# Mamba block: the skip term as a diagonal matmul, gating from PSUM, and the row scaling of two norms on ScalarE

## What was changed

A diagonal matrix of D is built once per channel block (`skip`). At the start of each half TensorE multiplies it with u into `yacc`, which starts the accumulation; the units then all add. The addition on VectorE is gone, and the gating reads `yacc` in PSUM directly, one product for each half, written over u. For both norms the subtraction of the mean and the scaling by 1/std, formerly one VectorE instruction for each of four row blocks, become a ScalarE activation with scale rstd and bias -mean\*rstd; VectorE makes that offset in one 128x4 instruction. Places in the order move as the lists at the end of each part show.

```diff
+        offs, offs2 = r.sb("offs", [P, JT]), r.sb("offs2", [P, JT])
+        skip = r.sb("skip", [P, MD, P])
...
+            def scaled_x(b, par):
+                act.wait_ge(off_ok.sem, off_ok.at(b))
+                for j in range(JT):
+                    nc.scalar.activation(x[:, j, :], x[:, j, :], ACT.Identity, bias=offs[:, j:j + 1], scale=rstd[:, j:j + 1]).then_inc(xn_ok.sem, 1)
+
+            def scaled_x1(b, par):
+                act.wait_ge(off2_ok.sem, off2_ok.at(b))
+                if before(b):
+                    act.wait_ge(h2_out.sem, h2_out.at(b - 1))
+                for j in range(JT):
+                    nc.scalar.activation(h2[:, j, :], x1[:, j, :], ACT.Identity, bias=offs2[:, j:j + 1], scale=rstd2[:, j:j + 1]).then_inc(xn2_ok.sem, 1)
...
-            periods(act, [(7, rstd_x), (15, turned)]
+            periods(act, [(7, rstd_x), (10, scaled_x), (15, turned)]
...
-                    + [(45, silu), (50, dbc_rows), (56, softplus), (114, rstd_x1), (125, turned2)], unit)
+                    + [(45, silu), (50, dbc_rows), (56, softplus), (114, rstd_x1), (117, scaled_x1), (125, turned2)], unit)
...
+            for m in range(MD):
+                nc.vector.tensor_scalar(skip[:, m, :], ident[:, :], vecs[:, 2, m:m + 1], None, ALU.mult).then_inc(ready.sem, 1)
...
-            def add_du(half):
+            def gated(half):
                 def step(b, par):
                     dve.wait_ge(acc_ok.sem, acc_ok.at(b, NS * (half + 1)))
-                    for m in (2 * half, 2 * half + 1):
-                        nc.vector.scalar_tensor_tensor(su[par][:, MD + m, :], su[par][:, MD + m, :], vecs[:, 2, m:m + 1],
-                                                       yacc[:, m % 2, :], ALU.mult, ALU.add).then_inc(yd_ok.sem, 1)
+                    nc.vector.tensor_tensor(su[par][:, MD + 2 * half:MD + 2 * half + 2, :], yacc[:, :, :],
+                                            su[par][:, 2 * half:2 * half + 2, :], ALU.mult).then_inc(z_ok.sem, 1)
                 return step
-            def gated(b, par):
-                dve.wait_ge(yd_ok.sem, yd_ok.at(b))
-                nc.vector.tensor_tensor(su[par][:, MD:, :], su[par][:, MD:, :], su[par][:, 0:MD, :], ALU.mult).then_inc(z_ok.sem, 1)
...
-            def scaled_x(b, par):
+            def offset_x(b, par):
                 dve.wait_ge(ln_rs.sem, ln_rs.at(b))
-                for j in range(JT):
-                    nc.vector.tensor_scalar(x[:, j, :], x[:, j, :], mom[:, 0, j:j + 1], rstd[:, j:j + 1],
-                                            ALU.subtract, ALU.mult).then_inc(xn_ok.sem, 1)
+                nc.vector.scalar_tensor_tensor(offs[:, :], mom[:, 0, :], -1.0, rstd[:, :], ALU.mult, ALU.mult).then_inc(off_ok.sem, 1)
...
-            periods(dve, [(4, norm_x), (9, scaled_x), (52, dt_out(0)), (54, dt_out(1)), (58, clip), (59, times_u),
-                          (82, add_du(0)), (98, add_du(1)), (99, gated), (107, residual(0)), (109, residual(1)),
-                          (111, norm_x1), (116, scaled_x1), (127, logits)], unit)
+            periods(dve, [(4, norm_x), (6, offset_x), (52, dt_out(0)), (54, dt_out(1)), (58, clip), (59, times_u),
+                          (82, gated(0)), (98, gated(1)), (107, residual(0)), (109, residual(1)),
+                          (111, norm_x1), (113, offset_x1), (127, logits)], unit)
...
-                if fresh and half:
-                    pe.wait_ge(yd_ok.sem, yd_ok.at(b, 2))
-                if fresh and not half and before(b):
-                    pe.wait_ge(yd_ok.sem, yd_ok.at(b - 1))
+                if fresh:
+                    if half or before(b):
+                        pe.wait_ge(z_ok.sem, z_ok.at(b, 1) if half else z_ok.at(b - 1))
+                    if not half:
+                        pe.wait_ge(silued.sem, silued.at(b, 1))
+                    for m in range(2):
+                        nc.tensor.matmul(yacc[:, m, :], skip[:, 2 * half + m, :], su[par][:, MD + 2 * half + m, :], start=True, stop=False)
                 pe.wait_ge(hc_ok.sem, hc_ok.at(b, q + 1))
                 for m in range(2):
                     ins = nc.tensor.matmul(yacc[:, m, :], ident[:, :], w[q % 4][:, m, :],
-                                           start=fresh, stop=(q % NS == NS - 1))
+                                           start=False, stop=(q % NS == NS - 1))
```

More of the change, by code:

```diff
@@ L232, in mamba @@
         da_ok, bu_ok, h_ok, hc_ok, acc_ok = (r.sig(n, per) for n, per in (("da_ok", UNITS), ("bu_ok", UNITS), ("h_ok", UNITS), ("hc_ok", UNITS), ("acc_ok", UNITS)))
-        yd_ok, z_ok = r.sig("yd_ok", MD), r.sig("z_ok")
+        z_ok, off_ok, off2_ok = r.sig("z_ok", 2), r.sig("off_ok"), r.sig("off2_ok")
         res_in, rep_in = r.sig("res_in", 16), r.sig("rep_in", 16)
@@ L520, in norm_x1, with offset_x1 @@
                 norm(b, x1, st2, mom2, st2_ok, mv2_ok)
-            def scaled_x1(b, par):
+            def offset_x1(b, par):
                 dve.wait_ge(rs2_ok.sem, rs2_ok.at(b))
[L524 to L528, removed]
+                nc.vector.scalar_tensor_tensor(offs2[:, :], mom2[:, 0, :], -1.0, rstd2[:, :], ALU.mult, ALU.mult).then_inc(off2_ok.sem, 1)
             def logits(b, par):
@@ L561, in _ @@
         def _(pe):
-            pe.wait_ge(ready.sem, 5)
+            pe.wait_ge(ready.sem, 5 + MD)
             def unit(b, q, par):
```

## The program it belongs to

```python
h = _layernorm(x, axis=-1) * (1 + ca) + sa
# inside the Mamba block, on h:
xz = h @ W_in
xs, res = jnp.split(xz, 2, axis=-1)
xc = conv(xs) + conv_b
u = silu(xc)
dt_raw, Bm, Cm = split(u @ W_x)
delta = clip(softplus(dt_raw @ W_dt + b_dt), DT_MIN, DT_MAX)
dA = exp(delta[..., None] * A);  dBu = delta[..., None] * u[..., None] * Bm
h_t = dA_t * h_{t-1} + dBu_t;    y_t = sum over n of h_t * C_t
y = y + u * D
out = y * silu(res) @ W_out
# after it
x = x + ga * out
h = _layernorm(x, axis=-1) * (1 + cb) + sb
```

## Baseline

| what | before |
|---|---|
| median of 3 runs | 3216.71 us (3214.51 to 3226.32) |
| profiled execution | 3216.36 us |
| its span | 3214.2 us |
| PE busy | 2630.9 us (82%) |
| DVE busy | 2440.5 us (76%) |
| ACT busy | 1481.2 us (46%) |
| POOL busy | 1057.8 us (33%) |
| mean granted TensorE clock | 0.911 |

### Profiler output for the unedited kernel

The page is one execution under the profiler, slowest core; times in us unless marked ns, Lnnn a source line. Parts: engine busy times, 40 slices in busy tenths (PEclk is TensorE's granted clock), DMA queues, the critical chain, the costliest instruction groups (busy, mean ns, idle before and its releaser), DMA issues. The chain is left out here.

```text
span 3214.2 us, 36160 instructions
## 1 busy us (share of the span) xinstructions
PE 2630.9 (82%) x12152; PEld 1732.2 (54%) x12152; DVE 2440.5 (76%) x2295; ACT 1481.2 (46%) x2212; POOL 1057.8 (33%) x625
## 2 busy tenths in 40 slices
PE   5879889897988665699999459989889749999970
PEld 2334334343433222599999424444444339999970
DVE  1399999999999996677777467888877566777755
ACT  1554454445454331288888422131311018888850
POOL 0155555556555563422222311121000032222216
PEclk8999999899999887699999779999999859999995
DMA  3244456444545542377676511020101016767656
GB/s 107 60 132 142 129 142 151 125 146 127 149 129 141 146 130 82 112 241 236 229 234 231 173 55 46 19 73 8 58 0 39 13 64 224 233 233 232 238 162 189
DMA packets 285779, 432.28 MB, mean 134 GB/s; under 512 B 28592, under 2 KB 186544, under 8 KB 285696
## 3 DMA queue, kind: packets, MB, share of 16 engines
q1 hardware_dynamic: 250848, 373.60, 39.0%
q0 software_dynamic: 13632, 37.24, 3.4%
q10 hardware_dynamic: 21216, 20.45, 1.8%
HBM read 385.02 MB, written 46.20 MB: 134 GB/s over the span
## 5 line engine op out<-in xcount | busy, mean ns | idle before, releaser
L548 POOL TENSOR_TENSOR mam_w<-mam_w,mam_bc 128x1024 f32<-128x1024 f32 x256 | 601.1, 2348 | 587.2 <-DVE mam_wp L447 587.2
L574 PE MATMUL mam_yacc<-mam_w,keep_ident 128*128 128x512 f32 x1024 | 529.1, 643 | 146.3 <-POOL mam_w L548 132.9
L453 DVE TENSOR_TENSOR_SCAN mam_w<-mam_dA,mam_wp 128x1024 f32<-128x1024 f32 x256 | 585.5, 2287 | 38.1 <-ACT mam_dA L359 8.8
L1502 PE MATMUL mix_bank<-mix_prod,keep_ident 128*128 128x512 f32 x1024 | 465.9, 613 | 77.5 <-DVE mix_prod L1383 42.0
L1035 PE MATMUL ex_hp<-ex_xTs,ex_w1s 128*128 128x256 f32 x3744 | 461.7, 282 | 11.6 <-issue 7.8
L1035 PEld LDWEIGHTS ex_hp<-ex_xTs,ex_w1s 128*128 128x128 f32 x3744 | 453.8, 191 | 12.8 <-issue 8.2
L1035 PE MATMUL ex_yp<-ex_w2s,ex_hids 128*128 128x256 f32 x3744 | 458.7, 282 | 0.7 <-DVE ex_w2s L995 0.7
L1035 PEld LDWEIGHTS ex_yp<-ex_w2s,ex_hids 128*128 128x128 f32 x3744 | 444.8, 189 | 1.1 <-DVE ex_w2s L995 1.1
L574 PEld LDWEIGHTS mam_yacc<-mam_w,keep_ident 128*128 128x128 f32 x1024 | 191.1, 199 | 442.2 <-POOL mam_w L548 239.3
L925 POOL DMA_INDIRECT ex_xin<-s_h,keep_source x156 | 197.2, 1264 | 674.7 <-PE ex_tp L1045 645.2
L359 ACT ACTIVATE mam_dA<-mam_delta,mam_a_neg 128x511 f32<-128x511 f32 x512 | 332.8, 711 | 165.5 <-DVE mam_w L453 164.7
(11 more groups left out here) (220 smaller groups left out, 2671.2 us busy)
## 6 DMA issues: line engine op xcount, KB each, us to landing
ex_w<-in_w SPq DMA_DIRECT2D x156, 1024.0 KB, 6.0
mam_bc<-s_bc SPq DMA_DIRECT2D x256, 512.0 KB, 4.7
s_ybuf<-ex_y ACTq DMA_DIRECT2D x78, 256.0 KB, 3.9
ex_b<-in_b SPq DMA_DIRECT2D x78, 128.0 KB, 5.8
mam_x<-in_x SPq DMA_DIRECT2D x8, 512.0 KB, 6.4
mam_xres<-in_x SPq DMA_DIRECT2D x8, 512.0 KB, 7.5
mam_rep<-s_modrow SPq DMA_DIRECT2D x8, 512.0 KB, 8.2
s_x<-mam_x SPq DMA_DIRECT2D x8, 512.0 KB, 5.7
```

The costliest lines, as they stand in the source:

```text
L453: nc.vector.tensor_tensor_scan(w[q % 4][:, :, :].rearrange("p m t -> p (m t)"), dA[q % 4][:, :, :].rearrange("p m t -> p (m t)"), wp[:, :, ...
L548: nc.gpsimd.tensor_tensor(w[q % 4][:, :, :], w[q % 4][:, :, :], cn, ALU.mult).then_inc(hc_ok.sem, 1)
L574: ins = nc.tensor.matmul(yacc[:, m, :], ident[:, :], w[q % 4][:, m, :], start=fresh, stop=(q % NS == NS - 1))
L1502: mm = nc.tensor.matmul(bank[:, b0 + i, :], ident[:, :], prod[n % 4][:, 512 * i:512 * (i + 1)], start=a, stop=z)
```

## Expected

VectorE was taken to bound the kernel where the change acts; net 4.9 us a batch, 39 us for eight, plus 4 us from GpSimd's order, gave 3216.7 - 43 = 3174 us, range 3162 to 3192.

## On the chip

New time over old: 0.9882, so faster.

The kernel after the change took 3182.81 us (median of 4 runs, 3177.45 to 3186.91) and the one before 3217.8 us (median of 4, 3214.51 to 3226.32): a ratio of 0.9882, with a 95% interval of 0.9869 to 0.9895, which is 38 us less (34 to 42).

The account below looks back on a forecast made before the run.

Parts of the forecast that it names:

- the main cause: Middle of the Mamba stage: VectorE, busy 191.5 of 200 us, sets the pace, so work taken off it shortens each batch.
- the multiplication of the row scalings by eight: Both norms: the net VectorE saving, row scalings of 2 x 1.38 us included, was counted in full for all eight batches.
- The skip addition and the gating product leave VectorE and two gating products from PSUM come: VectorE, per batch: 2 x 1.4 us of skip additions and 2.28 us of gating go; two products of about 1.28 us come.
- The row scalings of both norms leave VectorE: VectorE, per batch: eight row scalings, 2 x 1.38 us, go; two tiny offsets of 0.17 us come.
- Scalings and GpSimd's order together: Row scalings off VectorE plus GpSimd's recovered order, over eight batches: 23.4 us.
- GpSimd, which had waited for the row scaling and then run into VectorE's next products, comes earlier: Scaling of h2: ScalarE scales it earlier and GpSimd's order recovers, perhaps 0.5 us a batch, 4 us in all.
- TensorE stays just under VectorE: Four diagonal products per batch add some 3.5 us to TensorE; the period of about 138 us shrinks to 133.
- The strongest counter-case: Batch start: TensorE waits for gating, holds VectorE up 5 to 6 us a batch, ends near 3225 us; slower: chance 0.03.

## Afterwards

### Why the prediction was right, and where its terms were off

The kernel was forecast at 3174 us, 43 us less than before, with a range of 3162 to 3192 us; it took 3182.81 us, 38 us less by the ratio of the runs. The way, the range and the main cause held; the sum was some 5 us too large. One step of it was wrong, the multiplication of the row scalings by eight, and a gain that nobody had forecast hid part of that; so the closeness of the sum is in part luck.

The main cause of the gain is the work taken off VectorE, which sets the pace of the Mamba stage: it was busy 191 of 200 us in the middle of the stage before and after, its busy time over the program fell by 43.5 us, and the stage became 38.0 us shorter in one pair of profiles. Each half of the change made alone shows it: with the diagonal matmul and the gating from PSUM alone the ratio to the kernel before was 0.9943 (18 us), and with the row scalings on ScalarE alone 0.9947 (17 us).

- *The skip addition and the gating product leave VectorE and two gating products from PSUM come, forecast at some 2.5 us a batch.* Right. The gap between two scans in which the old gating product of four blocks stood fell by 1.99 us, the two gaps with a skip addition by 0.2 and 0.3 us, 2.5 us together. The new product of 1024 columns from PSUM took 1.21 us, forecast 1.28.
- *The row scalings of both norms leave VectorE, forecast at 2 x 1.38 us less two offsets of 0.17 us, times eight batches.* The size in mid-stage was right: the two scalings took 1.08 us and 1.28 us of VectorE's time (the second is 0.31 us of gap and 0.97 us of new collision), and the offsets lengthened no gap. The step that failed is the multiplication by eight. The first norm of batches 0 and 1 runs ahead of the scans, and the second norm of the last batch behind them. There VectorE does not set the pace, and ScalarE's four activations of 587 ns take 2.07 us where VectorE took 1.38. So 1.08 us was gained six times and not eight, and in the start and the end about 0.9 us each was lost: with the scalings alone moved, the first input product came 0.9 us later and the stretch behind the last scan was 1.0 us longer. Scalings and GpSimd's order together had been forecast at 23.4 us; with the scalings alone moved, the scans gained 17.9 us.
- *GpSimd, which had waited for the row scaling and then run into VectorE's next products, comes earlier, forecast at 0.5 us a batch.* The mechanism was right, the size was 0.9 us in mid-stage: VectorE's product with B, 1.23 us without a GpSimd instruction ahead of it, was 1.87 us too long before and 0.97 us after. Moving GpSimd's scaling one place later, with nothing else changed, made that product 3.34 us long instead of 3.10 and the kernel 0.14% slower, 1.4 us of it in the scans, so it is what VectorE does while GpSimd runs that counts. The Trainium skill, page "SBUF — State Buffer", section "Who interferes with whom", says that "a DVE instruction with at most one SBUF input, outside the 2-port perf modes, does not contend with GpSimd". The trace agrees: the evictions from PSUM kept their 1.38 us beside a GpSimd instruction. The product with two inputs in SBUF grew from 1.23 to 2.20 us.
- *TensorE stays just under VectorE.* Right as to its load: with the added matmuls doubled the ratio was 0.9881, against 0.9882. TensorE's matmuls were busy 186 of 200 us, then 187. The strongest counter-case, that TensorE waits for the gating, falls behind the ring of four buffers between the engines and gives the gain back, did not come: VectorE's waits for TensorE in the scans stayed under 2 us in all.
- *Not foreseen, a loss:* the building of the four diagonal matrices stands ahead of the first norm on VectorE and costs 0.9 us once. With the longer scaling on ScalarE the first input product came 1.7 us later, counted from the start of the stage, and the first scan 1.6 us.
- *Not foreseen, a loss:* in one period of the kernel after, the granted clock was at half while TensorE made an input product that ScalarE evicts ahead of dA, the exp that the scan waits for, and the scan came 1.65 us later. With the skip matmul and the gating alone that happened in four periods and cost 5.9 us. That is 4.3 us of the 6.9 us by which the whole (35.0 us in the scans) gained more than its two halves (10.2 and 17.9); the rest is small differences in several gaps, whose cause is not shown. Before the change the half clock met an earlier input product in those periods, for which no scan waited, and cost nothing.
- *Not foreseen, a gain:* behind the last scan the gating is 2.5 us shorter, and the output product took 7.17 us at the full clock instead of 10.12 us at a mean granted clock of 0.71, with TensorE idle for 1.3 us ahead of it and not 3.8. Before the change the granted clock fell inside that idle stretch, which the record of the clock shows: 1.00 from 1249 to 1250 us, 0.50 from 1250.1 to 1250.8 us.

In the stage of the two profiled runs: -1.6 + 35.0 + 4.6 = 38.0 us.

### What to carry to other kernels

When one engine is busy 95% of a stage, price a change by the gaps between its repeated long instruction, here the scans, and count for each removed instruction in how many periods it really stands in such a gap: at the start and the end of the stage the replacement may be the slower one. Two instructions that were placed apart can collide after any shift, so look at what the bounding engine does in the microseconds in which the other one runs. Idle time of TensorE in front of a group of matmuls can cost twice, once as the wait and once as a slower clock: at the end of this stage 2.5 us less of waiting came with 2.95 us less for the same 32 matmuls. And a stretch at the lower clock that nothing waits for can slip to a place where something does.

### What the runs showed of the hardware

- TensorE's granted clock has two levels in the records, full (2.4 GHz) and half (1.2 GHz). The same four matmuls of an input product took 1.96 us at full clock and 3.75 us wholly at half clock (3.55 us at a mean of 0.55). The half-clock stretches between first and last scan added up to 126 us before and 75 us after the change, although the mean load of TensorE in the middle of the stage rose only from 178.5 to 186 of 200 us.
- The level of a group went with the idle time before it, at the end of the stage in all seven profiled kernels: after 3.8 us of idle time the output product of the last batch took 10.12, 10.22 and 8.86 us (before the change, with the scalings alone, with GpSimd one place later), at a mean granted clock of 0.71 in the first and 0.81 in the last; after 1.3 us of idle time it took 7.17 us in each of the four other kernels. The Trainium skill, page "TensorE: Matmul & The Clock Gate", section "HAM oscillation — how this bites in real kernels", describes the same pattern, a clock that falls in waits between bursts of matmuls, and this the trace shows too. In mid-stage an input product behind 5.2 to 6.1 us of idle time took 3.5 to 3.8 us in all 14 such periods, while behind 2.0 to 2.7 us of it both levels occurred. In the kernel with the skip matmul and the gating alone, three more matmuls put ahead of that product left 0.0 to 1.6 us of idle time there; it ran at full clock in all five periods, and the next input product, behind 4.2 to 4.3 us of idle time, met the half clock in all five.
- A VectorE product of 128x1024 with both inputs in SBUF took 1.23 us when it started first, and 2.20, 3.10, 3.34 and 3.37 us in four places where a GpSimd instruction of some 2.35 us had started before it; GpSimd's own instruction took 3.26 us and not 2.34 us where VectorE's product had started first.
- A VectorE instruction of 128x4 elements between two units (0.15 us) lengthened no gap between scans: it stayed at 3.73 us.
